# A gated attention and mixture-of-experts block: a third row buffer for the last block, normalisations and transposes in another order, 18 idle transposes for 22

**Profile.** One profiled execution on the slowest core, in us unless ns is written; L12 is line 12 of the kernel. 1 busy time (PEld: TensorE's weight loads), 2 busy tenths in 40 slices (PEclk: granted clock), 3 DMA queues, 4 the chain that ended last, 5 costly groups with the idle time before them and its releaser, 6 DMA issues.

```text
span 521.3 us, 10673 instructions
## 1 busy us (share of the span) xinstructions
PE 478.3 (92%) x3566; PEld 441.9 (85%) x3588; DVE 351.9 (68%) x864; ACT 295.3 (57%) x747; POOL 189.6 (36%) x257
## 2 busy tenths in 40 slices
PE   4899999999999886399999999999999999999991
PEld 3677888887878764399899999999999999999991
DVE  5697888889797997648776764675844858534340
ACT  5877878687778771427564643565633737324140
POOL 7527546686867576500303030112022030310302
PEclk9999999999999997589999999999999999999997
DMA  5999232414233511172757460465532464200111
GB/s 163 258 221 263 61 42 63 98 47 83 60 65 82 195 51 62 52 265 82 233 175 189 139 183 10 82 220 100 211 59 29 129 190 131 31 11 11 15 16 20
DMA packets 41650, 57.34 MB, mean 110 GB/s; under 512 B 3721, under 2 KB 38576, under 8 KB 39552
## 3 DMA queue, kind: packets, MB, share of 16 engines
q1 hardware_dynamic: 35008, 48.49, 31.9%
q0 software_dynamic: 6144, 8.07, 9.2%
q10 hardware_dynamic: 448, 0.14, 0.2%
HBM read 36.24 MB, written 16.72 MB: 102 GB/s over the span
## 4 chain that ended last, share of the span: by engine, by line
PE 56%; DVE 2%; issue 1%; DMA 0%; POOL 0%; another core or an unknown queue 0%; ACT 0%; DVEq 0%; POOLq 0%
PE bank L1487 18%; PE bank L1489 17%; PE bank L1488 17%; PE bank L1481 2%; PE bank L1415 1%; DMA expert_rows<-xr,slotu 0%; PE bank L1281 0%; POOL out_tokens L549 0%; PE bank L1273 0%; DVE xr L843 0%; DVE ysc L1183 0%; DVE xr L841 0%; DVE topi L884 0%; PE bank L1466 0%
## 5 line engine op out<-in xcount | busy, mean ns | idle before, releaser
L549 POOL DMA_INDIRECT out_tokens<-ysc,rows x32 | 49.8, 1558 | 243.9 <-DVE ysc L1183 237.3
L1487 PE MATMUL bank<-bXh,wh 128*128 128x384 f32 (+1 forms) x384 | 121.9, 318 | 1.5 <-issue 1.2
L1489 PE MATMUL bank<-bXh,wl 128*128 128x384 f32 (+1 forms) x384 | 121.8, 317 | 0.0
L1488 PE MATMUL bank<-bXl,wh 128*128 128x384 f32 (+1 forms) x384 | 121.8, 317 | 0.0
L762 ACT ACTIVATE sil<-bank 128x384 f32<-128x384 f32 (+1 forms) x96 | 43.8, 456 | 126.6 <-PE bank L1489 126.5
L1162 DVE TENSOR_TENSOR hF<-sil,bank 128x384 f32<-128x384 f32 (+1 forms) x96 | 49.0, 510 | 76.2 <-ACT sil L762 74.0
L633 ACT ACTIVATE p<-bank,nm 128x128 f32<-128x128 f32 x256 | 73.7, 384 | 25.1 <-DVE nm L942 25.0
L1487 PE MATMUL bank<-wh,hH 128*128 128x256 f32 x256 | 73.8, 288 | 0.3 <-DVE ysc L1183 0.3
L1488 PEld LDWEIGHTS bank<-bXl,wh 128*128 128x128 f32 x384 | 72.7, 189 | 1.3 <-issue 1.3
L1487 PEld LDWEIGHTS bank<-bXh,wh 128*128 128x128 f32 x384 | 72.7, 189 | 0.5 <-issue 0.5
L1489 PEld LDWEIGHTS bank<-bXh,wl 128*128 128x128 f32 x384 | 72.6, 189 | 0.0
(11 more groups left out here) (144 smaller groups left out, 815.9 us busy)
## 6 DMA issues: line engine op xcount, KB each, us to landing
stage<-in_w12T SPq DMA_DIRECT2D x16, 1024.0 KB
stage<-in_w3T SPq DMA_DIRECT2D x8, 1024.0 KB
expert_rows<-padrow SPq DMA_DIRECT2D x8, 662.5 KB, 8.9
rows<-expert_rows SPq DMA_DIRECT2D x7, 662.5 KB, 4.2
kM<-k SPq DMA_DIRECT2D x62, 64.0 KB, 2.4
cT<-in_ctxT SPq DMA_DIRECT2D x8, 256.0 KB, 3.3
out_tokens<-x_all SPq DMA_DIRECT2D x8, 256.0 KB
x_all<-in_x SPq DMA_DIRECT2D x2, 640.0 KB, 5.6
```

What stands on the lines that cost most here:

```text
L549: pool.indirect_dma_start(out=out, out_offset=bass.IndirectOffsetOnAxis(rows[par][:, c, D + E:ROW].bitcast(U32), 0), in_=ysc[par][:, c, :] ...
L1487: nc.tensor.matmul(out_ap, ah, bh, start=start, stop=False)
L1488: nc.tensor.matmul(out_ap, ah, bl, start=False, stop=False)
L1489: return nc.tensor.matmul(out_ap, al, bh, start=False, stop=stop)
```

**Starting point.**

| what | before |
| --- | --- |
| median of 3 runs | 522.93 us (522.92 to 523.03) |
| the profiled execution | 523.19 us |
| its span in the trace | 521.3 us |
| TensorE busy | 478.3 us (92%) |
| VectorE busy | 351.9 us (68%) |
| ScalarE busy | 295.3 us (57%) |
| GpSimd busy | 189.6 us (36%) |
| mean granted clock | 0.971 |

**Task.**

```python
x = x + tanh(g_xattn[0]) * attention(layernorm(x), ctx_1024, ctx_1024)
# mixture of experts, on xf = x.reshape(T, D)
xn = (xf - mu) / sqrt(var + 1e-05) * ln_gamma + ln_beta
logits = clip(xn @ Wr.T, -CLAMP, CLAMP)
ex = exp(logits - logits.max(-1))
probs = ex / (ex.sum(-1) + 1e-12)
top_p, top_i = top_k(probs, 2)
order = argsort(top_i.reshape(-1), stable=True)    # tokens of one expert, in order
rank = arange(T * 2) - offsets[e_s]
buf = zeros((E, cap, D)).at[e_s, pos].set(xn[t_s], mode='drop')
g, u = einsum('ecd,efd->ecf', buf, W12) split in two
y = einsum('ecf,edf->ecd', silu(g) * u, W3)
out = zeros((T, D)).at[t_s].add(y_slot * weight)
x = x + tanh(g_ffn[0]) * out
```

**Modification.** The last block gets a row buffer and a slot table of its own (number 2), whose scatters count on the second semaphore. On GpSimd the last block's first reciprocal deviation is computed between scatters of an earlier block, and its token numbers are written before the scatters of the block ahead. On VectorE each of the last block's two normalisations moves ahead of routing work: the first ahead of the probabilities and slots of the block before, the second ahead of the whole routing of the last block's first sequence. On TensorE the transposes of the second sequence move ahead of the ranks of the first, whose ranks now stand ahead of the second's logits. The idle transposes before the first expert's rows go from 22 to 18.

```diff
--- before.py
+++ after.py
@@ -112,7 +112,7 @@
         padrow = sb(pa, "padrow", [P, CT, ROW], F32)
         zrow = sb(pa, "zrow", [P, D], F32)
         mhalf = sb(pa, "mhalf", [P, SEQS], F32)
-        xr = [sb(pa, f"xr{i}", [P, SB, ROW], F32) for i in range(2)]
+        xr = [sb(pa, f"xr{i}", [P, SB, ROW], F32) for i in range(3)]
         xnT = sb(pa, "xnT", [P, DC, SB * T], F32)
         st2 = sb(pa, "st2", [P, SB, 6], F32)
         mv2 = sb(pa, "mv2", [P, SB, 2], F32)
@@ -138,7 +138,7 @@
         lower = sb(pa, "lower", [P, E, E], F32)
         many_l = sb(pa, "many_l", [P, E, E], F32)
         pastf = sb(pa, "pastf", [P, E], F32)
-        slotu = [sb(pa, f"slotu{i}", [P, K * SB], U32) for i in range(2)]
+        slotu = [sb(pa, f"slotu{i}", [P, K * SB], U32) for i in range(3)]
         pa.close()
 
 
@@ -474,7 +474,7 @@
                 c = r * SB + j
                 pool.indirect_dma_start(out=buf, out_offset=bass.IndirectOffsetOnAxis(slotu[mpar][:, c:c + 1], 0),
                                         in_=xr[mpar][:, j, :], in_offset=None, bounds_check=E * CAP - 1,
-                                        oob_is_err=False).then_inc(scattered[mpar], 16)
+                                        oob_is_err=False).then_inc(scattered[min(mpar, 1)], 16)
 
             def body(n, par, prev1, prev2, cur, nxt, nxt2, reuse):
                 if prev1:
@@ -495,6 +495,8 @@
                         scatter(par, 0, j)
                 if nxt:
                     values_third(n + 1, 1 - par)
+                else:
+                    norm2(n, 0)
                 if prev2:
                     for j in range(SB):
                         scatter(par, 1, j)
@@ -523,19 +525,17 @@
             body(NSB - 2, 0, True, True, True, True, False, NSB // 2 - 2)
             body(NSB - 1, 1, True, True, True, False, False, NSB // 2 - 1)
             token_numbers(NSB - 2, 0)
-            norm2(NSB - 1, 0)
+            token_numbers(NSB - 1, 2)
             rows_known(NSB - 2)
             scatter(0, 0, 0)
             norm2(NSB - 1, 1)
             scatter(0, 0, 1)
             for j in range(SB):
                 scatter(0, 1, j)
-            pool.wait_ge(scattered[1], 16 * K * SB * ((NSB - 1) // 2))
-            token_numbers(NSB - 1, 1)
             for one in range(SB):
                 rows_known(NSB - 1, one)
                 for r in range(K):
-                    scatter(1, r, one)
+                    scatter(2, r, one)
             pool.memset(lnv[:, :], 1.0).then_inc(pool_sent, 1)
 
 
@@ -833,11 +833,9 @@
 
             def normalize2(j):
 
-                m, mpar = NSB - 1, (NSB - 1) % 2
-                i = SB * m + j
+                i = SB * (NSB - 1) + j
                 dve.wait_ge(pool_rs2, 2 * i + 2)
-                dve.wait_ge(scattered[mpar], 16 * K * SB * (m // 2))
-                r = xr[mpar][:, j, 0:D]
+                r = xr[2][:, j, 0:D]
                 dve.scalar_tensor_tensor(r, x_tile(i), mv2[:, j, 0:1], gab[:, :], ALU.subtract, ALU.mult).then_inc(dve_xg, 1)
                 dve.wait_ge(dve_xg, j + 1)
                 dve.scalar_tensor_tensor(r, r, lnr[:, j:j + 1], beb[:, :], ALU.mult, ALU.add).then_inc(dve_xr, 1)
@@ -1085,21 +1083,21 @@
             heads_scale(halves - 1, 3, None)
             shifted_logits(NSB - 2, Xo)
             choose_experts(NSB - 2)
+            normalize2(0)
             all_probs(NSB - 2, 0)
             slots(NSB - 2, 0, Xo)
-            normalize2(0)
             gated(NSB - 1, 1, 1, Xp)
             stats2(NSB - 1, 1)
+            normalize2(1)
             shifted_logits(NSB - 1, S[0], 0)
             choose_experts(NSB - 1, 0)
-            normalize2(1)
-            all_probs(NSB - 1, 1, 0)
-            slots(NSB - 1, 1, S[0], 0)
+            all_probs(NSB - 1, 2, 0)
+            slots(NSB - 1, 2, S[0], 0)
             shifted_logits(NSB - 1, S[1], 1)
             choose_experts(NSB - 1, 1)
             sum_exps(NSB - 1, 1)
             guard_sum(NSB - 1, 1)
-            slots(NSB - 1, 1, S[1], 1, True)
+            slots(NSB - 1, 2, S[1], 1, True)
 
 
             dve.wait_ge(pe_cnt, 1)
@@ -1453,12 +1451,16 @@
             pe.wait_ge(dve_lg, NSB - 1)
             ranks(NSB - 2, Xo)
             project_out(second, Xp)
-            for one, bk in ((0, S[0]), (1, S[1])):
-                pe.wait_ge(act_exp, G - 1 + one)
-                x2_columns(NSB - 1, 1, bk, one)
-                logits(NSB - 1, bk, one)
-                pe.wait_ge(dve_lg, NSB + one)
-                ranks(NSB - 1, bk, one)
+            pe.wait_ge(act_exp, G - 1)
+            x2_columns(NSB - 1, 2, S[0], 0)
+            logits(NSB - 1, S[0], 0)
+            pe.wait_ge(act_exp, G)
+            x2_columns(NSB - 1, 2, S[1], 1)
+            pe.wait_ge(dve_lg, NSB)
+            ranks(NSB - 1, S[0], 0)
+            logits(NSB - 1, S[1], 1)
+            pe.wait_ge(dve_lg, NSB + 1)
+            ranks(NSB - 1, S[1], 1)
 
 
             pe.wait_ge(dve_idx, NSB + 1)
@@ -1490,7 +1492,7 @@
 
             for s in range(2):
                 pe.wait_ge(scattered[s], 16 * K * SEQS // 2)
-            keep_running(O[0], 22)
+            keep_running(O[0], 18)
             for a in range(2):
                 rows_columns(0, 0, 1, a)
             keep_running(O[0], 10)
```

**Estimate beforehand.** Between attention and the first expert matmul a serial chain, no full engine, was taken to set the time. 0.75 us from routing plus 0.45 us from fewer idle transposes made 1.2 us, so 521.7 us, range 520.9 to 522.9.

**Effect.** Change in run time: -0.47%.

The changed kernel takes 520.82 us (median of 15 runs, 519.41 to 522.3) against 523.03 us (median of 15, 522.03 to 525.75) for the kernel before: ratio 0.9953, 95% interval 0.9941 to 0.9965.

A forecast was written before the change was run, and what follows sets the result against it.

The forecast's parts named there:

- The first term: Routing of the last block: last slots and scatters gain 0.75 us, logits of the last sequence starting at 211.2 instead of 211.95.
- the second: Before the first expert's row transposes: four fewer idle transposes, 0.84 us of work, of which about 0.45 us is gained.
- The chain sets the time and what it gains reaches the end: Between attention and first expert matmul: no engine is full, a serial chain sets the experts' start, its gain reaches the end undiminished.
- The first normalisation fills an idle gap of 1.09 us ahead of the slots of the block before, so those slots come no later: VectorE, last block's first sequence: two operations of about 0.48 us move into a 1.09 us gap; the slots come no later.
- the last sequence's gated residual: Last block, last sequence: gated residual and statistics come up to 0.8 us earlier.
- The saved copy of the token numbers and the dropped wait for the scatters are not on the path: Last block's routing: the saved token copy and dropped scatter wait are not on the path; no gain counted.
- The first sequence's slots stay near where they were: Last block's routing: while the last slots and scatters gain 0.75 us, the other sequence's slots stay near where they were.
- The last sequence's logits start 0.75 us earlier: TensorE, last block: transposes come about 1.5 us earlier, but logits stand behind the other sequence's ranks, starting 211.2 instead of 211.95.
- TensorE's order: TensorE, last block: last sequence's transposes about 1.5 us earlier, its logits behind the other's ranks; part of the 0.75 us term.
- The second normalisation starts at once because it was moved ahead: VectorE, last sequence: normalisation, begun 1.31 us after its reciprocal deviation at 209.66, now starts at once, near 208.1.
- Four idle transposes fewer give 0.45 us: TensorE before the first expert: rows land about 224.5, row transposes started at 224.99; about 0.45 us of 0.84 is gained.
- The other side, a clock that rises late: TensorE, first expert: 18 transposes end before rows land; six row, ten idle transposes at 1.2 GHz cost over 1.5 us; 523.4 us.

**Why the direction was right and the size was not.**

The prediction gave 521.7 us, a gain of 1.2 us; 2.2 us was measured (520.82 against 523.03 us, ratio 0.9953, 0.9941 to 0.9965). Its sum was 0.75 us from the routing of the last block and 0.45 us from the four idle transposes left out. The first term was too small, the second can't be found.

Times in this section, where nothing else is said, are counted in each trace from one moment, the clip of the logits of the block before the last on VectorE, since whole executions are shifted against each other by up to 1.3 us there. The main cause of the gain is a shorter routing chain in the last block: the transposes of its second sequence start at 7.90 us and not 9.82, and the last scatter at 15.08 us and not 17.16. A second trace of the old order, of the kernel before with 18 idle transposes, has the last scatter at 16.70 us, so the chain is 1.6 to 2.1 us shorter. With 22 idle transposes put back the changed kernel kept the whole gain (520.49 us, last scatter at 15.07).

- **The chain sets the time and what it gains reaches the end.** Right, as far as the spread between runs lets it be seen. The load of the rows follows the last scatter by 2.30 to 2.32 us in all eight traces, whatever the order before it, and from the first expert matmul to the end of the span it takes 293.1 to 294.4 us in all of them (294.1 before, 293.6 changed). The Trainium skill, page "DMA: Bandwidth & Descriptors", section "Anatomy of one DMA — SWDGE (gpsimd) path", puts the fixed cost of such a transfer at about 2.0 us, most of it the receipt of the last byte. The 2.30 us, which also hold the moving of the bytes, are in keeping with that size; how they divide the traces don't show.
- **The first normalisation fills an idle gap of 1.09 us ahead of the slots of the block before, so those slots come no later.** Only so in the one trace. Another trace of the same order has no gap there, and has 0.95 us ahead of the normalisation itself, where VectorE waits for scatters to free the row buffer. The slots are complete at 3.93 us in the changed kernel, against 4.21 and 3.02 in the two traces of the old order. Against the second they are 0.9 us late, yet the last sequence's gated residual starts earlier than in either (3.84 us against 5.04 and 4.89, where up to 0.8 us was forecast). So the move pays by sparing VectorE its waits (0.95 us for the buffer, and with the third buffer alone still 0.39 us for the reciprocal deviation, which GpSimd now computes earlier), not by filling a gap ahead of the slots.
- **The saved copy of the token numbers and the dropped wait for the scatters are not on the path.** Wrong. The kernel before with the third buffer alone took 522.35 us (ratio 0.9973, 0.9952 to 0.9994) and had its last scatter at 16.20 us instead of 16.70 or 17.16. And the new order can't do without the buffer: with two buffers it took 525.26 us, with VectorE waiting 3.73 us for scatters. The copy was hidden in the old order, where GpSimd stood 1.06 and 0.75 us ahead of the second sequence's scatters in the two traces. In the new order with two buffers, where the copy and a wait stand between scatters again, they make the last scatter some 0.76 us later, which is what is left of its 4.57 us once the late normalisation's 3.81 are taken off.
- **The first sequence's slots stay near where they were.** They came 0.6 to 0.7 us earlier (start of their last operation at 10.18 us against 10.90 and 10.76), and that was needed. In the changed kernel the scatters of the two sequences follow each other without a real pause (the second's first one starts 0.32 us after the one before ended, against 0.30 back to back), so GpSimd's queue would now allow that scatter hardly earlier than the second sequence's slots do.
- **The last sequence's logits start 0.75 us earlier.** Right mechanism, but this is the term that was mis-sized: they started 1.90 us earlier than in the kernel before (9.05 against 10.95 us), and 1.76 us earlier than in the other trace of the old order (10.81). The prediction allowed 3.1 us from the start of the second normalisation to these logits, since choice, ranks and logits now stand in a row; the changed kernel's trace has 2.31 us, no more than the 2.29 us of the trace before, so the first sequence's choice and ranks held nothing up. That is 0.8 us of the miss. The normalisation itself also started earlier, at 6.74 us after the clip, where 7.1 was taken.
- **TensorE's order.** The prediction saw it as part of the same term. With the old order put back on TensorE alone, the normalisation still started at 6.74 us but its transposes waited behind the first sequence's ranks until 9.10, and the last scatter came at 16.11 us, 1.03 us later (521.37 us by the median).
- **The second normalisation starts at once because it was moved ahead.** Wrong as to the reason. Put back behind the first sequence's choice of experts it still started at 6.73 us, and the kernel took 520.12 us. It waits for the reciprocal deviation in both. What freed VectorE is, by the traces, the early first normalisation: with the second one put back, the first sequence's logits are clipped at 5.15 us, against 7.46 before. No run moved the first one alone.
- **Four idle transposes fewer give 0.45 us.** Not found. The kernel before with 18 of them took 523.28 us beside 523.16 (ratio 0.9998, 0.9982 to 1.0015); a gain of 0.45 us lies inside that interval. The prediction took the landing of the rows, 4.05 us after their load in the trace before, as a constant; over eight traces it is 3.12 to 5.26 us. Where it is 3.12, four transposes fewer do help (from load to first expert matmul 6.11 us with 18 and 7.39 with 22; 0.9 us of this is the earlier start of the row transposes, the rest the clock, which rose 3.8 us after the first idle transpose in the one trace and 5.8 in the other); in the trace with 18 and a landing after 5.26 us TensorE stood 1.15 us and nothing was gained.
- **The other side, a clock that rises late, so that six row transposes and ten idle ones run at 1.2 GHz at a cost of over 1.5 us.** It exists, but is smaller and doesn't hang on the count of idle transposes. From the start of the row transposes to the first expert matmul it took 2.2 or 2.3 us where they ran at 2.4 GHz (changed kernel, kernel before, kernel before with 18) and 2.6 to 2.8 us where they ran at 1.2 GHz. The slow case came with 22 idle transposes (the changed kernel with 22, the kernel before with the third buffer) as well as with 18 (the changed kernel with TensorE's old order, with two buffers, with the late second normalisation). So it costs some 0.5 us: the ten idle ones after the rows' took 1.25 to 1.34 us in all eight traces, so the clock had always risen by about then. The Trainium skill, page "TensorE: Matmul & The Clock Gate", section "Part 1: The HAM clock gate", calls the warm-up "run-variable". The traces agree: the clock rose 3.8 to 6.0 us after the first idle transpose in the eight of them.

The shares don't add up cleanly: the buffer alone shortens the chain by 0.50 us (0.96 against the other trace of the old order), TensorE's order by 1.03 us when everything else is in place, and the changed kernel without TensorE's new order is only 0.09 us ahead of the buffer alone (last scatter at 16.11 against 16.20). They work together: the early first normalisation lets the second start 1.3 us earlier (6.74 against 8.04 us), and only TensorE's order lets that be used. The medians, whose ratios have intervals of 0.12 to 0.25% either side, show the whole and that the buffer has a share, but not each of these steps. Neither the early first normalisation nor the early copy of the token numbers was tried by itself with three buffers.

**What to carry to other kernels.**

When a step waits for its buffer, find out where it stands once the wait is gone, before an order is changed around it: here the new order gains 2.2 us with a third buffer and loses over 2 with two. Moving work ahead on one engine pays only if the engine that takes its result up can turn to it; look at both queues together. And a filler sized to the landing of a transfer in one trace is sized to chance if that landing moves by two microseconds between traces.

**What the runs showed of the hardware that was not expected.**

- The load of the first expert's 384 rows landed 3.12, 3.12, 4.05, 4.11, 4.23, 4.59, 4.78 and 5.26 us after its issue in the eight traces. What sets it was not found.
- A wait can move: the same instructions of the kernel before waited 1.09 us ahead of the slots in one trace and 0.95 us ahead of the normalisation in another, and the normalisation started within 0.16 us of the same moment. For the first the profile names no engine or queue of this program ("remote"), and what it was stays open.
- Entering a later expert, TensorE waited once for something the profile doesn't show, for 1.2 us in the trace before, 0.6 us in the changed kernel's, 1.4 us with 22 idle transposes and not at all in the kernel with the late second normalisation. This moves single executions by as much as the steps studied here.
- In the kernel before with 18 idle transposes the clock stayed at 2.4 GHz while TensorE did nothing from about 224.2 to 225.4 us of the trace (granted clock 1.00).
